# Second attention: exponential of the odd score banks taken on ScalarE, one head at a time, without the subtraction on VectorE

## The chip, the cores and the metric

The kernel runs on one core of a Trainium2 chip. The metric is the device time of one execution in microseconds. Before the change the median of three runs is 614.45 us (612.88, 614.45 and 617.3).

## The reference, cut to what matters

The whole program is two adaptive-layer-norm blocks on eight samples of 256 tokens with 128 channels: an attention with local and latent heads, a mixture-of-experts layer, a second attention, and a feed-forward layer with quantised operands. The change touches the second attention alone:

```python
def _L1_attn_ref(x, Wq, Wk, Wv, Wo):      # 16 heads of 8 channels, window 64
    ...                                   # q, k, v: x @ W.T, split into heads
    qb = q.reshape(B, H, nb, W, D)        # blocks of 64 queries
    k2 = jnp.concatenate([kp, kb], axis=3)    # 128 keys: the block before and its own
    scores = jnp.einsum('bhnqd,bhnkd->bhnqk', qb, k2) * scale
    scores = jnp.where(mask[None, None], scores, -1e30)
    p = jax.nn.softmax(scores, axis=-1)
    out = jnp.einsum('bhnqk,bhnkd->bhnqd', p, v2)
    return out.transpose(0, 2, 1, 3).reshape(B, T, C) @ Wo.T
```

A softmax subtracts from each row of scores its largest one and then takes the exponential. The sum of a row comes out of a column of ones in V, and the division by it is done later.

## The kernel before, in words

The function `attention1` (line 836) is written as one program for each engine, with semaphores between them. It goes through the eight samples b = 0..7. Each sample has eight slots k = 0..7, and `spell` (line 88) writes the slots out one after the other: every engine runs its own slot function for (b, k), strictly in that order. The engines therefore meet only at semaphores, and on one engine nothing overtakes.

A sample has two tiles of 128 tokens, t = 0 and 1. Slots 0 to 3 are the first tile and slots 4 to 7 the second; this text calls them the first and the second **half** of a sample. In each half the scores lie in four PSUM banks, p = 0..3, of 128 rows by 512 columns: four heads with 128 keys each. There are 64 such banks in all, 32 with an odd p.

What happens to bank k (its p is k mod 4):

- TensorE writes the mask into the bank by a matmul (`mask_bank`, line 1094, matmul at L1097). Masks 0 to 2 of the next half are issued in slots 1 to 3 (4 slots ahead of their use); mask 3 is issued at the start of the half that it belongs to, directly ahead of the scores. A mask waits until its bank has been read in the half before.
- TensorE adds the scores of all four banks in one go (`scores`, L1106, 16 matmuls, one signal at their end).
- VectorE takes the maximum of each head (L957, `tensor_reduce`, into `nmax`) and subtracts it (L959) while it writes the scores to `prob` in SBUF. The signal is `s_shift`. That subtraction is the last read of the bank, so the masks wait for `s_shift`.
- ScalarE takes the exponential of `prob` in place (L1034, 128x512), signal `s_prob`.
- TensorE transposes it two slots later (`turn`, L1115, four transposes into `bankT`), and ScalarE copies the result to `pT` (`store_probs`, L1020). In slot k ScalarE first copies bank k-2 and then takes the exponential of bank k.
- TensorE multiplies with V in slots 2 and 6 (`values`, L1131).

In between, further jobs share two PSUM banks (`JOBS`, line 840): T (transposed tokens; copied by ScalarE to `hT` at L1004) in slot 0, KQ (L1072, copied at L1007) and CT (L1086, copied at L1014) in slot 1, Y (L1091) in slot 2, LT (L1081) in slot 4, V (L1076, copied at L1011) in slot 5. ScalarE copies `OL` at L1038 in slot 3. On VectorE `combine_rows` (L1232, L1236) stands in slot 1 behind a fetch by DMA that GpSimd issues (L1223), `gate_y` (L973) and `stats_of` (L945, L949) in slot 3, `ff_stats` (L159, L164) in slot 6 and `combine` (L965, L967) in slot 7. GpSimd spreads the keys after the KQ copy (L903) and then mixes rows into x (L1244, L1247), for which `stats_of` waits.

Of the kernel before, what the change touches and what calls it, by code (L numbers as in the profile page):

```python
# [5 lines left out]
ALU = mybir.AluOpType  # L6
ACT = mybir.ActivationFunctionType
# [4 lines left out]
AX = mybir.AxisListType.X  # L12

P = 128
# [31 lines left out]
def wait(eng, sem, value):  # L46

    if isinstance(value, int) and value <= 0:
        return
    eng.wait_ge(sem, value)  # L50


def settle(eng):

    eng.nop(nofuse=True)
# [27 lines left out]
def has(b, lo, hi):  # L83

    return not isinstance(b, int) or lo <= b < hi
# [69 lines left out]
def ff_stats(nc, dve, m, b):  # L155
    stats, mv = m["ff_stats"], m["ff_mv"]
    wait(dve, m["s_ff_rstd"], b)
    for t in range(T):
        last = nc.vector.bn_stats(stats[:, t, :], m["x"][:, T * b + t, :])  # L159
    last.then_inc(m["s_ff_stats"], 1)  # L160
    dve.wait_ge(m["s_ff_stats"], b + 1)
    settle(dve)
    for t in range(T):
        last = nc.vector.bn_aggr(mv[:, t, :], stats[:, t, :])  # L164
    last.then_inc(m["s_ff_mv"], 1)
# [670 lines left out]
def attention1(nc, m):  # L836

    W, KW, NU = 64, 128, 8
# [3 lines left out]
    with ExitStack() as ctx:  # L842
        def sb(name, shape, dt=F32):
            return ctx.enter_context(nc.sbuf_tensor(f"b_{name}", shape, dt))

        def pb(name):
            return ctx.enter_context(nc.psum_tensor(f"b_{name}", [P, 512], F32))

        def sem(name):
            return ctx.enter_context(nc.semaphore(f"b_{name}"))  # L850
# [7 lines left out]
        V_sb = [sb(f"V{k}", [P, 16 + 4 * H * VB]) for k in range(2)]  # L858
        V = [v[:, 16:16 + 4 * H * VB].rearrange("p (g e) -> p g e", e=VB) for v in V_sb]
        prob = sb("prob", [P, 4, 512])  # L860
        nmax = sb("nmax", [P, 2, 4])
        pT = sb("pT", [P, NU, 512])
        OL = sb("OL", [P, 512])
        rec = sb("rec", [P, T * H])
# [6 lines left out]
        bankS = [pb(f"S{p}") for p in range(4)]  # L871
# [5 lines left out]
        s_scores, s_shift, s_prob, s_tr, s_pT, s_pv, s_OL = [sem(n) for n in [  # L877
            "scores_ready", "shifted", "probs_ready", "probs_transposed", "pT_ready", "pv_done", "O_read"]]
# [58 lines left out]
        @block.vector  # L937
        def _(dve):
            link = m["dve_chain"] = Chain(dve, m["dve_chain"].sem, m["dve_chain"].n)

            def stats_of(b):
                wait(dve, s_xn, b - 1)
                dve.wait_ge(m["s_mix"], b + 1)
                for t in range(T):
                    last = nc.vector.bn_stats(stats[:, t, :], x[:, T * b + t, :])  # L945
                link(last)
                settle(dve)
                for t in range(T):
                    last = nc.vector.bn_aggr(mv[:, t, :], stats[:, t, :])  # L949
                last.then_inc(s_mv, 1)  # L950

            def softmax_shift(n, b, k):
                p = k % 4
                dve.wait_ge(s_scores, 2 * b + k // 4 + 1)
                s3 = bankS[p][:].rearrange("p (h k) -> p h k", h=4)
                mx = nmax[:, p % 2, :]
                link(nc.vector.tensor_reduce(mx, s3, AX, ALU.max))  # L957
                wait(dve, s_tr, n - 3)
                nc.vector.tensor_tensor(prob[:, p, :].rearrange("p (h k) -> p h k", h=4), s3,  # L959
                                        mx.unsqueeze(2).to_broadcast([P, 4, KW]), ALU.subtract).then_inc(s_shift, 1)  # L960

            def combine(b):
                dve.wait_ge(filled["LT"], b + 1)
                o = bank_of["LT"][:].rearrange("p (g e) -> p g e", e=16)
                link(nc.vector.reciprocal(rec[:], o[:, :, 8]))  # L965
                wait(dve, filled["CT"], b)
                nc.vector.tensor_tensor(comb[:], o[:, :, 0:8], rec[:].unsqueeze(2).to_broadcast([P, T * H, HD]), ALU.mult)\  # L967
                    .then_inc(read["LT"], 1)

            def gate_y(b):  # L970
                dve.wait_ge(filled["Y"], b + 1)
                dve.wait_ge(s_x, b + 1)
                nc.vector.tensor_tensor(yg[:], bank_of["Y"][:, 0:256].rearrange("p (t c) -> p t c", t=T),  # L973
                                        rows[:, 0, b, :].unsqueeze(1).to_broadcast([P, T, C]), ALU.mult).then_inc(read["Y"], 1)

            def slot(b, k, par):
                if has(b, 0, B):
                    softmax_shift(NU * b + k, b, k)
                if k == 1 and has(b, 0, B - 2):
                    combine_rows(nc, dve, link, m, b + 2)  # L980
                if k == 3 and has(b - 2, 0, B):
                    gate_y(b - 2)
                if k == 3 and has(b, 0, B - 2):
                    stats_of(b + 2)
                if k == 6 and has(b - 2, 0, B - 1):
                    dve.wait_ge(s_x, b)
                    ff_stats(nc, dve, m, b - 2)
                if k == 7 and has(b - 1, 0, B):
                    combine(b - 1)

            def prologue():
                combine_rows(nc, dve, link, m, 1)
                stats_of(1)

            spell(dve, NU, slot, prologue)

        @block.scalar
        def _(act):
            def evacuate(b, par, name):
                bank = bank_of[name]  # L1000
                act.wait_ge(filled[name], b + 1)
                if name == "T":
                    wait(act, filled["V"], b)
                    last = nc.scalar.activation(hT[:, PAD:PAD + T * P], bank[:, 0:T * P], ACT.Identity,  # L1004
                                                bias=modT[:, 1, 0, bass.ds(b, 1)], scale=modT[:, 1, 1, bass.ds(b, 1)])
                elif name == "KQ":
                    last = nc.scalar.copy(KQ[par][:].rearrange("p a k -> p (a k)"), bank[:])  # L1007
                elif name == "V":
                    if isinstance(b, int) and b == 0:
                        act.wait_ge(s_ones, 1)  # L1010
                    last = nc.scalar.copy(V[par][:, :, 0:HD], bank[:].rearrange("p (g d) -> p g d", d=HD))  # L1011
                elif name == "CT":
                    wait(act, filled["Y"], b)
                    last = nc.scalar.copy(combT[:], bank[:, 0:256].rearrange("p (t q) -> p t q", t=T))  # L1014
                last.then_inc(read[name], 1)

            def store_probs(n, half, u):
                act.wait_ge(s_tr, n + 1)
                wait(act, s_pv, half - 1)
                nc.scalar.copy(pT[:, u, :], bankT[:]).then_inc(s_pT, 1)  # L1020

            def slot(b, k, par):
                if isinstance(b, int) and b == B and k == 7:
                    act.wait_ge(m["s_ff_rstd"], 1)
                    for t in range(T):
                        nc.scalar.activation(m["first_xn"][:, t, :], x[:, t, :], ACT.Identity, bias=m["ff_shift"][:, t:t + 1],
                                             scale=m["ff_rstd"][:, t:t + 1])
                if k < 2 and has(b - 1, 0, B):
                    store_probs(NU * b + k - 2, 2 * b - 1, NU + k - 2)
                if k >= 2 and has(b, 0, B):  # L1030
                    store_probs(NU * b + k - 2, 2 * b + (k - 2) // 4, k - 2)
                if has(b, 0, B):
                    act.wait_ge(s_shift, NU * b + k + 1)
                    nc.scalar.activation(prob[:, k % 4, :], prob[:, k % 4, :], ACT.Exp).then_inc(s_prob, 1)  # L1034
                if k == 3 and has(b - 1, 0, B):
                    act.wait_ge(s_pv, 2 * b)
                    wait(act, filled["LT"], b - 1)
                    nc.scalar.copy(OL[:], bankO[:]).then_inc(s_OL, 1)  # L1038
                for at, name, db in JOBS:
                    if at == k and has(b + db, 0, B) and name not in ("LT", "Y"):  # L1040
                        evacuate(b + db, (par + db) % 2, name)

            def prologue():
                nc.scalar.activation(warm[:], m["mhalf"][:], ACT.Exp)

            spell(act, NU, slot, prologue)

        @block.tensor
        def _(pe):
# [43 lines left out]

            def mask_bank(b, t, p):
                mask = m["maskb"][:, 128 + 128 * t:256 + 128 * t].unsqueeze(1).to_broadcast([P, 4, KW])
                wait(pe, s_shift, NU * b + 4 * t - 4 + p + 1)
                nc.tensor.matmul(bankS[p][:], identb[:], mask, start=True, stop=False)  # L1097

            def scores(b, t, par):
# [938 lines left out]
```

## Time and profile before

| | us |
|---|---|
| median of three runs | 614.45 |
| the profiled execution, its own time | 613.45 |
| its span, first to last instruction | 611.6 |
| second attention: first score maximum to the first maximum of the last half | 374.70 to 501.12 |

The span is what the trace covers; 1.85 us of the execution lie outside it. Over the whole span TensorE is busy for 67%, VectorE for 60%, ScalarE for 42% and GpSimd for 49%. The second attention is about a quarter of it. Times in the rows are microseconds from the start of the span.

### The profile page before, as it was taken

To read this page: it belongs to the slowest core of one execution; us is meant where nothing else is said; L and a number is where in the kernel's file an instruction comes from. 1 tells how busy PE (TensorE), PEld (TensorE's weight loads), DVE (VectorE), ACT (ScalarE), POOL (GpSimd) and SP (SyncE) were. 2 spreads that over 40 slices of the span, in tenths; PEclk is the share of its full clock that TensorE was granted. 3 is DMA by queue.
4 is the path that set the end of the run, shared out by engine and by line. 5 is a ranking of instruction groups with operands and counts; after the bars stand their busy time and mean duration, and the time that the engine had idled before them with its cause. 6 is when DMAs were issued, how large, how long until landed. Compare 5 with 4: busy or idle time off the path is not lost. (4 is left out here: it accounts for less than half of the span.)

```text
span 611.6 us, 14263 instructions
## 1 busy us (share of the span) xinstructions
PE 409.3 (67%) x5030; PEld 302.2 (49%) x5030; DVE 365.9 (60%) x865; ACT 257.1 (42%) x523; POOL 297.7 (49%) x565
## 2 busy tenths in 40 slices
PE   4686889998737100499998035788888884557673
PEld 4344556665526000499998022455565553334443
DVE  3353667777546810167674113787888783699993
ACT  1144556665602010366663012566766663422220
POOL 2774566775127477211110467566777212446531
PEclk9987999999955555599999555899999998678996
DMA  6789200000021011122221000000000000000000
GB/s 183 278 295 422 123 3 2 0 1 3 2 91 49 24 50 51 57 71 78 80 73 52 22 18 18 18 15 15 15 15 19 2 2 1 2 1 18 9 18 26
DMA packets 26174, 33.98 MB, mean 56 GB/s; under 512 B 3440, under 2 KB 21376, under 8 KB 25344
## 3 DMA queue, kind: packets, MB, share of 16 engines
q1 hardware_dynamic: 22976, 28.71, 13.7%
q0 software_dynamic: 2048, 4.20, 2.5%
q8 instruction: 36, 0.59, 0.4%
q10 hardware_dynamic: 1088, 0.26, 0.2%
q14 instruction: 26, 0.21, 0.1%
HBM read 17.65 MB, written 15.52 MB: 54 GB/s over the span
## 5 line engine op out<-in xcount | busy, mean ns | idle before, releaser
L957 DVE TENSOR_REDUCE b_nmax<-b_S 128x4 f32<-128x512 f32 x64 | 43.4, 678 | 20.4 <-PE b_S L1106 20.4
L1034 ACT ACTIVATE b_prob<-b_prob 128x512 f32<-128x512 f32 x64 | 40.5, 632 | 24.7 <-DVE b_prob L959 24.5
L1020 ACT COPY b_pT<-b_T 128x512 f32<-128x512 f32 x64 | 37.3, 582 | 26.2 <-PE b_T L1115 26.1
L1115 PE MATMUL b_T<-con,b_prob 128*128 128x128 f32 x256 | 40.8, 283 | 11.0 <-ACT b_pT L1020 11.0
L1574 ACT ACTIVATE e_hid<-e_H,b1T 128x256 f32<-128x256 f32 x92 | 36.2, 477 | 25.9 <-PE e_H L1644 25.9
L1365 POOL COPY e_w<-w 128x512 f32 x23 | 14.1, 619 | 65.9 <-PE e_Y L1655 65.9
L446 POOL COPY a_V<-a_vtok 32x128 f32<-32x128 f32 (+1 forms) x128 | 36.6, 286 | 18.4 <-ACT a_gz L633 13.2
L959 DVE TENSOR_TENSOR b_prob<-b_S,b_nmax 128x512 f32<-128x512 f32 x64 | 44.2, 691 | 2.2
L1115 PEld LDWEIGHTS b_T<-con,b_prob 128*128 128x128 f32 x256 | 29.1, 143 | 32.5 <-ACT b_prob L1034 16.3
L1655 PE MATMUL e_Y<-e_w,e_hid 128*128 128x128 f32 x368 | 44.7, 275 | 0.0
L1655 PEld LDWEIGHTS e_Y<-e_w,e_hid 128*128 128x128 f32 x368 | 42.8, 192 | 0.0
L662 ACT ACTIVATE a_prob<-a_prob 128x512 f32<-128x512 f32 x48 | 30.3, 631 | 25.4 <-DVE a_prob L528 25.1
L1358 POOL DMA_INDIRECT expert_rows<-e_hrow,gidx x32 | 31.6, 988 | 18.7 <-issue 18.7
L1223 POOL DMA_INDIRECT pair_rows<-expert_rows,place x32 | 33.2, 1037 | 14.2 <-issue 7.0
L526 DVE TENSOR_REDUCE a_nmax<-a_S 128x8 f32<-128x512 f32 x48 | 32.6, 679 | 10.5 <-PE a_S L765 10.5
L1635 PE MATMUL e_X<-con,e_rows_in 128*128 128x128 f32 x46 | 9.3, 286 | 43.2 <-DMA e_rows_in<-expert_rows 42.1
L528 DVE TENSOR_TENSOR a_prob<-a_S,a_nmax 128x512 f32<-128x512 f32 x48 | 33.2, 691 | 6.7 <-PE a_T L785 3.2
L652 ACT COPY a_pT<-a_T 128x512 f32<-128x512 f32 x48 | 28.1, 586 | 19.4 <-PE a_T L785 18.8
L785 PE MATMUL a_T<-con,a_prob 128*128 128x128 f32 x192 | 30.8, 283 | 2.5 <-ACT a_pT L652 1.4
L1939 PE MATMUL q_gu<-q_wguT,q_hqT 128*128 128x352 f32 x64 | 28.1, 598 | 6.3 <-DVE q_u L1849 4.0
L1097 PE MATMUL b_S<-maskb,identb 128*128 128x512 bf16 x64 | 24.9, 410 | 7.1 <-DVE b_prob L959 6.9
L1494 DVE CAST e_hT0h<-e_X 128x256 fp32r<-128x256 f32 x12 | 5.0, 418 | 39.5 <-PE e_X L1635 39.5
(329 smaller groups left out, 1111.8 us busy)
## 6 DMA issues: line engine op xcount, KB each, us to landing
expert_rows<-w SPq DMA_DIRECT2D x4, 2048.0 KB, 14.8
e_rows_in<-expert_rows SPq DMA_DIRECT2D x23, 128.0 KB, 2.2
expert_rows<-e_y SPq DMA_DIRECT2D x23, 128.0 KB, 1.8
rows<-modulation SPq DMA_DIRECT2D x1, 2048.0 KB, 9.9
w<-in_L_ffn_W SPq DMA_DIRECT2D x1, 2048.0 KB, 15.4
gates<-modulation SPq DMA_DIRECT2D x2, 512.0 KB, 4.8
e_rows<-modulation SPq DMA_DIRECT2D x1, 1024.0 KB, 4.7
out<-x SPq DMA_DIRECT2D x8, 128.0 KB, 1.8
```

Source lines behind the costliest of these rows:

```text
L446: last = nc.gpsimd.tensor_copy(V[par][row:row + W, windows[0]::J, :, 9 * r:9 * r + 8], src[:, 0:len(windows), :, r, :])
L526: link(nc.vector.tensor_reduce(mx, s3, AX, ALU.max))
L528: nc.vector.tensor_tensor(prob[:, r, :].rearrange("p (h k) -> p h k", h=8), s3, mx.unsqueeze(2).to_broadcast([P, 8, 64]), ALU.subtract).th ...
L957: link(nc.vector.tensor_reduce(mx, s3, AX, ALU.max))
L959: nc.vector.tensor_tensor(prob[:, p, :].rearrange("p (h k) -> p h k", h=4), s3, mx.unsqueeze(2).to_broadcast([P, 4, KW]), ALU.subtract).th ...
L1020: nc.scalar.copy(pT[:, u, :], bankT[:]).then_inc(s_pT, 1)
L1034: nc.scalar.activation(prob[:, k % 4, :], prob[:, k % 4, :], ACT.Exp).then_inc(s_prob, 1)
L1115: last = nc.tensor.transpose(bankT[:, P * i:P * i + P], prob[:, r, P * i:P * i + P], ident)
L1223: nc.gpsimd.indirect_dma_start(m["pair_rows"][:, k, t, :], None, m["row_dram"], bass.IndirectOffsetOnAxis(m["place"][:, k, t:t + 1], 0), b ...
L1358: nc.gpsimd.indirect_dma_start(m["row_dram"], bass.IndirectOffsetOnAxis(m["gidx"][:, k, mt:mt + 1], 0), hrow[:, mt, :], None, bounds_check ...
L1574: nc.scalar.activation(hid[j % 2][:, c, :], bankH[2 * (j % 2) + c // 2][:, SLOTS * (c % 2):SLOTS * (c % 2) + SLOTS], ACT.Gelu_apprx_tanh, ...
L1655: last = nc.tensor.matmul(bankY[j % 2][:, C * t:C * t + C], hid[j % 2][:, c, P * t:P * t + P], w2s[j % NW][:, c, :], start=c == 0, stop=c ...
```

## The change

In banks with an odd p the subtraction on VectorE goes away. VectorE reduces with `negate=True`, so that `nmax` holds the negated maximum, and signals `s_shift` from the reduction. ScalarE reads the scores from the PSUM bank and takes exp(score + bias) with that value as bias. A bias is one number for each row and each head has its own maximum, so there are four instructions of 128x128 in place of one of 128x512. The bank's last reader is then ScalarE, so the next mask of an odd bank waits for `s_prob`. Even banks stay as they were. `nmax` grows from two to four sets.

```diff
-        nmax = sb("nmax", [P, 2, 4])
+        nmax = sb("nmax", [P, 4, 4])
...
-                mx = nmax[:, p % 2, :]
+                mx = nmax[:, p, :]
+                if p % 2 == 1:
+                    wait(dve, s_prob, n - 3)
+                    nc.vector.tensor_reduce(mx, s3, AX, ALU.max, negate=True).then_inc(s_shift, 1)
+                    return
                 link(nc.vector.tensor_reduce(mx, s3, AX, ALU.max))
...
                     act.wait_ge(s_shift, NU * b + k + 1)
-                    nc.scalar.activation(prob[:, k % 4, :], prob[:, k % 4, :], ACT.Exp).then_inc(s_prob, 1)
+                    if k % 2 == 1:
+                        wait(act, s_tr, NU * b + k - 3)
+                        for h in range(4):
+                            last = nc.scalar.activation(prob[:, k % 4, KW * h:KW * h + KW], bankS[k % 4][:, KW * h:KW * h + KW], ACT.Exp,
+                                                        bias=nmax[:, k % 4, h:h + 1])
+                        last.then_inc(s_prob, 1)
+                    else:
+                        nc.scalar.activation(prob[:, k % 4, :], prob[:, k % 4, :], ACT.Exp).then_inc(s_prob, 1)
...
-                wait(pe, s_shift, NU * b + 4 * t - 4 + p + 1)
+                wait(pe, s_prob if p % 2 == 1 else s_shift, NU * b + 4 * t - 4 + p + 1)
```

## Rows read from the trace of the kernel before

**Rows 1.** Stretch, us: busy PE, PEld, DVE, ACT, POOL (instructions), clock, DMA, GB/s:

```profile
444.56:453.43 8.87, 7.52 (x116) 5.18 (x116) 7.32 (x17) 6.35 (x12) 6.76 (x13) 1.00 0.08 19
453.43:461.10 7.67, 6.54 (x113) 4.28 (x112) 6.51 (x17) 5.03 (x9) 5.48 (x10) 1.00 0.07 17
```

**Rows 2.** Timeline of VectorE: start, us, instruction, [idle before <-what ended it].

```profile
444.56 0.69 DVE L957 TENSOR_REDUCE b_nmax<-b_S 128x4 f32<-128x512 f32 x1 [0.88 <-PE b_S L1106]
...
458.81 0.69 DVE L959 TENSOR_TENSOR b_prob<-b_S,b_nmax 128x512 f32<-128x512 f32 x1
...
461.10 0.69 DVE L957 TENSOR_REDUCE b_nmax<-b_S 128x4 f32<-128x512 f32 x1 [0.88 <-PE b_S L1106]
```

**Rows 3.** Timeline of TensorE, both halves of sample 4:

```profile
451.37 0.68 PE L1097 MATMUL b_S<-maskb,identb 128*128 128x512 bf16 x2
451.98 1.11 PE L1106 MATMUL b_S<-b_Kz,b_KQ 32*64 32x512 f32 x16
...
459.55 0.39 PE L1097 MATMUL b_S<-maskb,identb 128*128 128x512 bf16 x1 [0.81 <-DVE b_prob L959]
459.87 1.11 PE L1106 MATMUL b_S<-b_Kz,b_KQ 32*64 32x512 f32 x16
```

**Rows 4.** Timeline of ScalarE, sample 4:

```profile
447.46 0.64 ACT L1034 ACTIVATE b_prob<-b_prob 128x512 f32<-128x512 f32 x1
448.38 0.59 ACT L1007 COPY b_KQ<-b_J 128x512 f32<-128x512 f32 x1 [0.28 <-PE b_J L1072]
...
451.57 0.59 ACT L1020 COPY b_pT<-b_T 128x512 f32<-128x512 f32 x1 [0.62 <-PE b_T L1115]
452.06 0.63 ACT L1034 ACTIVATE b_prob<-b_prob 128x512 f32<-128x512 f32 x1
...
458.57 0.59 ACT L1020 COPY b_pT<-b_T 128x512 f32<-128x512 f32 x1 [0.28 <-PE b_T L1115]
459.53 0.63 ACT L1034 ACTIVATE b_prob<-b_prob 128x512 f32<-128x512 f32 x1 [0.38 <-DVE b_prob L959]
```

**Rows 5.** Timeline of ScalarE: four biased activations of the experts; two of first_xn.

```profile
265.03 1.57 ACT L1574 ACTIVATE e_hid<-e_H,b1T 128x256 f32<-128x256 f32 x4 [1.20 <-PE e_H L1644]
...
511.46 0.88 ACT L1026 ACTIVATE first_xn<-x,ff_shift,ff_rstd 128x128 f32<-128x128 f32 x2
```

**Rows 6.** Groups of ScalarE by form: busy us, mean ns | idle before.

```profile
L1020 ACT COPY b_pT<-b_T 128x512 f32<-128x512 f32 x64 | 37.3, 582 | 26.2 <-PE b_T L1115 26.1
...
L1014 ACT COPY b_combT<-b_J 128x256 f32<-128x256 f32 x8 | 3.0, 374 | 2.9 <-PE b_J L1086 2.9
```

**Rows 7.** Timeline of ScalarE: bank 3 in halves that differ from sample 4's.

```profile
383.75 0.57 ACT L1020 COPY b_pT<-b_T 128x512 f32<-128x512 f32 x1
...
393.30 0.63 ACT L1034 ACTIVATE b_prob<-b_prob 128x512 f32<-128x512 f32 x1
...
401.10 0.63 ACT L1034 ACTIVATE b_prob<-b_prob 128x512 f32<-128x512 f32 x1
...
500.06 0.63 ACT L1034 ACTIVATE b_prob<-b_prob 128x512 f32<-128x512 f32 x1
```

**Rows 8.** Timeline of VectorE: first maximum of the halves that bound the sum.

```profile
387.21 0.69 DVE L957 TENSOR_REDUCE b_nmax<-b_S 128x4 f32<-128x512 f32 x1 [1.97 <-PE b_S L1106]
...
394.36 0.69 DVE L957 TENSOR_REDUCE b_nmax<-b_S 128x4 f32<-128x512 f32 x1 [1.77 <-PE b_S L1106]
...
493.89 0.69 DVE L957 TENSOR_REDUCE b_nmax<-b_S 128x4 f32<-128x512 f32 x1 [0.88 <-PE b_S L1106]
...
501.12 0.69 DVE L957 TENSOR_REDUCE b_nmax<-b_S 128x4 f32<-128x512 f32 x1 [1.52 <-PE b_S L1106]
```

**Rows 9.** Timeline of TensorE, sample 0 at its half clock:

```profile
384.56 0.61 PE L1097 MATMUL b_S<-maskb,identb 128*128 128x512 bf16 x1 [0.93 <-DVE b_prob L959]
385.09 2.01 PE L1106 MATMUL b_S<-b_Kz,b_KQ 32*64 32x512 f32 x16
```

**Rows 10.** Busy time as in Rows 1, in a stretch of the first attention:

```profile
40.00:50.00 10.00, 6.71 (x206) 4.52 (x204) 8.72 (x17) 5.32 (x11) 7.48 (x24) 0.99 0.80 308
```

## The prediction

> **What bounds the kernel now.** I read the page's busy times first, then busy times by half of a sample, then the timelines of the three engines through one steady sample, and last the rows of the halves that differ. In sample 4 VectorE is busy for 7.32 + 6.51 = 13.83 of 16.54 us (84%), TensorE for 85% and ScalarE for 69% [rows 1]. Nobody is full, so the turn of the halves has to be followed.
>
> The reader is to see what happens at a seam. VectorE starts its last subtraction (bank 3) at 458.81 and ends it at 459.50 [rows 2]. TensorE, idle for 0.81 us on just that, starts mask 3 at 459.55 and the scores at 459.87; they take 1.11 [rows 3]. VectorE, idle meanwhile, starts the next first maximum at 461.10 [rows 2]. From "bank 3 is free" to the next half's first maximum it is thus 461.10 - 459.50 = **1.60 us**, in which VectorE has nothing new to reduce. The other seam, at 453.43, hangs less on VectorE: masks 2 and 3 go out together at 451.37 [rows 3]. So what releases bank 3, and when, sets the length of a half.
>
> ScalarE doesn't stand in this loop now. It starts the exponential of bank 3 at 452.06 in the first half and at 459.53 in the second [rows 4], later than the subtraction needs to be done. In the first half it has just copied bank 1 (451.57, after 0.62 us idle for the transpose), in the second bank 5 (458.57, after 0.28 us idle) [rows 4]. That order is fixed.
>
> **What one odd exponential costs.** Before: one 128x512 with 0.63 us [rows 4]. After: four of 128x128 out of PSUM with a bias from SBUF. The trace doesn't show this form. Nearest are four biased activations out of PSUM of 256 columns each, 1.57 us together [rows 5]. A copy of 512 columns takes 0.582 and one of 256 takes 0.374 [rows 6]: 0.208 for 256 columns, 0.104 for 128. Four pieces shorter by 0.104 each: 1.57 - 0.42 = **1.15 us** from first start to signal. The next ScalarE instruction can start some 0.09 us before that end (instructions on it overlap by that much: below), so the engine is taken for about 1.06 us against about 0.53 before. Bounds: below, the old instruction cut to 128 columns is 0.63 - 3 x 0.104 = 0.32, and at an overlap of 0.10 (the copy at 451.57 has 0.59, the next starts 0.49 on [rows 4]) four take 0.32 + 3 x 0.22 = 0.98. Above, two activations of 128x128 with both scale and bias by pointer take 0.88 [rows 5], thus 0.49 for one and 0.39 for each further one: 0.49 + 3 x 0.39 = 1.66. I take 1.15, as that row has the same source, one pointer and four in a row.
>
> The Trainium skill ("ScalarE: Activation LUTs", What ACT_TABLE_LOAD costs) gives an activation with a bias by pointer 280 ns and 0.833 ns for each column, with 93 ns of overlap; an estimate by that page is 4 x 0.387 - 3 x 0.093 = 1.27 us. By it the sum below would be 0.12 higher for each of 15 seams, 1.8 us in all.
>
> **VectorE** loses 32 subtractions of 0.69 us [rows 2], 22 us of busy time. That is a gain only where VectorE ends the wait. The wider `nmax` and the two added waits (on `s_prob` ahead of an odd maximum, on `s_tr` ahead of an odd exponential) cost nothing: the bank was masked only after that `s_prob`, and the copy ahead on ScalarE already waited for a later transpose. Masks of bank 1 now wait for its exponential: that starts at 447.46 [rows 4] and would end at 448.61, while TensorE, with the KQ, CT and V products on its way, is a slot past that mask only at 451.37 [rows 3]; this is hidden, and would cost only if the exponential ended beyond some 450. No DMA is added or moved.
>
> **First half of a steady sample.** Bank 3 is now released by the end of its exponential. ScalarE reaches that after the copy of bank 1, 452.06 - 444.56 = 7.50 us after the first maximum [rows 2, 4]. What leads there is not touched: the longer exponential of bank 1 (447.46 + 1.06 = 448.52) delays the KQ copy from 448.38 by 0.14 [rows 4] and the CT copy after it, but the transposes stand behind other TensorE work, and ScalarE still has its 0.62 us of idle time to absorb it. So the half lasts 7.50 + 1.15 + 1.60 = **10.25 us** against 8.87 [rows 1]: +1.38. GpSimd's chain behind KQ, on which `stats_of` hangs, moves by 0.14 and falls below this. What is queued behind TensorE's wait for mask 3: the scores, the transposes, the rest of its half.
>
> **Second half.** The copy of bank 5 starts 458.57 - 453.43 = 5.14 us after the half's first maximum [rows 1, 4]. That maximum will start closer behind the scores (0.12 us, as at 461.10 behind 459.87 + 1.11; now, at 453.43, it is 0.34 behind 451.98 + 1.11 [rows 3], held back by VectorE's other work), which makes TensorE's share 0.22 later: 5.36. Then 0.48 for the copy's place in the queue (451.57 to 452.06 [rows 4]), 1.15 and 1.60: **8.59 us** against 7.67 [rows 1]: +0.92. VectorE delivers bank 7's maximum well ahead. A steady sample thus goes from 16.54 to 18.84 us.
>
> **The sum.** From 387.21 to 501.12 lie seven second halves (samples 0 to 6) and seven first ones (1 to 7), 113.91 us now [rows 8]. New:
> - Sample 0's second half: the exponential of its last bank at 393.30, 6.09 after 387.21 [rows 7, 8], so 6.09 + 2.75 = 8.84. Six more at 8.59: 51.54.
> - Sample 1's first half: 401.10 - 394.36 = 6.74 [rows 7, 8], 9.49. Five steady ones (samples 2 to 6): 51.25. Sample 7's: 500.06 - 493.89 = 6.17, 8.92.
>
> Together 130.04, so +16.1. In sample 2 a fetch now holds VectorE up; the later schedule hides that, and 10.25 stands. Before 387.21: ScalarE's copy at 383.75 [rows 7], plus 0.47, plus 1.15 is 385.37 against mask 3 at 384.56 [rows 9] less 0.05, +0.9. After 501.12 no mask waits any more and VectorE's saving helps a little, -0.2. Sum **+16.8**, on the profiled execution's own 613.45: **630.3**. That execution is 1.0 below the median of the runs, within their spread; I say **630**.
>
> With 0.98 for the four the 15 seams give 0.17 less each: 627.7. With 1.66 they give 0.51 more each, 7.7, and the copies behind bank 5's exponential come 0.35 later in seven halves, 2.5: 640.5.
>
> **Rivals.**
> 1. **Faster, VectorE was the bound** (chance 0.04). Every half shortens by its two subtractions, which advance VectorE by 0.61 each (its next instruction starts 0.08 before their end). 32 x 0.61 = 19.5 us: 594. The Trainium skill ("Perfetto Trace Analysis", Identifying the Most-Contended Engine) says to optimise the engine with the highest occupancy first, among VectorE, ScalarE and GpSimd here VectorE. The rival decides if ScalarE gets to bank 3's exponential as soon as the maximum is there and finishes it before TensorE asks. For it: the 0.81 us of TensorE idle on VectorE [rows 3]. Against it: ScalarE arrives at 452.06 and 459.53 behind a transpose, not behind VectorE alone, and TensorE isn't ready for mask 3 before 451.37 in the first half anyway.
> 2. **No change** (0.10). The exponential of bank 3 gets its turn early, 1.15 us on ScalarE replace two subtractions of 0.61 on VectorE, and the loop is as long as it was: 613. This needs the copy ahead of it to come earlier. ScalarE idles 0.62 us ahead of that copy in the first half and 0.28 in the second [rows 4], all of it on TensorE's transposes; even without it that is less than the 1.38 and 0.92.
> 3. **The clock falls too** (0.04). TensorE now stands still for some 1.5 us at each seam. In sample 0 at half clock the scores take 2.01 instead of 1.11 and a mask 0.61 for 0.39 [rows 3, 9], 1.1 more on the seam and about as much in the transposes: some 2 x 16 = 32 us, 662. Against it: in the first attention, TensorE 67% busy, the granted clock is 0.99 [rows 10], and after the change it would be 14.06 of 18.84, 75%.
>
> My forecast has 0.82. The range 618 to 641 takes in the bounds of the piece cost and, below, part of the gains that I hold to be hidden; it leaves out both far cases and most of no change. A measurement of this kernel tells about 1% (6 us) from no change. Slower by over 1%: 0.82 + 0.04 = 0.86, within 0.10, faster 0.04.
>
> **What would show it.** Right: odd exponentials as four rows of about 0.37 us, 1.15 together; ScalarE's copy of bank 1 still about 7.0 us after the first maximum, mask 3 directly behind the end of bank 3's exponential with ScalarE as the releaser, a steady sample of 18.8 us, VectorE idle for over 2 us at the seam; clock 1.00. Wrong: mask 3 released by VectorE or by nothing; a steady sample under 17 us; ScalarE starting bank 3's exponential directly on VectorE's maximum; pieces of 0.5 us or more.

## The result, and the profile after

The changed kernel takes 633.48 us (median of 4 runs, 633.0 to 634.43); the kernel before took 615.75 in the same comparison (612.88 to 617.3). The ratio is 1.0295 with a 95% interval of 1.025 to 1.0341: slower by 3%. The forecast was 630, in a range of 618 to 641, and a chance of 0.86 for slower. The profiled execution takes 633.0 with a span of 631.2, 19.55 more than the one before; 16.8 were forecast. By the medians the change costs 17.7 us. The forecast started from 613.45, the time of the one profiled execution before, and the median before is 615.75 here; that alone is 2.3 of the 3.5 us between 630 and 633.48.

I read the changed kernel as the one before: first the busy time in the two halves of a steady sample. Columns are the stretch in us, then the busy time of TensorE, its weight loads, VectorE, ScalarE and GpSimd with instruction counts, the granted clock, DMA share and GB/s.

```profile
454.42:464.66 10.24, 7.38 (x114) 4.96 (x114) 6.03 (x15) 7.07 (x18) 6.03 (x14) 1.00 0.03 9
464.66:473.26 8.60, 6.76 (x114) 4.58 (x114) 5.17 (x12) 5.86 (x15) 6.45 (x11) 1.00 0.08 23
```

A sample lasts 18.84 us against 16.54 [rows 1], with VectorE busy for 11.20 instead of 13.83. The engine that was relieved is now idle for 7.6 us a sample, and the sample is 2.3 us longer. The timelines show where (start, duration, instruction, and in brackets the idle time ahead of it and what ended it). TensorE:

```profile
461.23 0.38 PE L1108 MATMUL b_S<-maskb,identb 128*128 128x512 bf16 x1
463.12 0.39 PE L1108 MATMUL b_S<-maskb,identb 128*128 128x512 bf16 x1 [1.51 <-ACT b_prob L1041]
463.44 1.11 PE L1117 MATMUL b_S<-b_Kz,b_KQ 32*64 32x512 f32 x16
...
471.72 0.39 PE L1108 MATMUL b_S<-maskb,identb 128*128 128x512 bf16 x1 [1.51 <-ACT b_prob L1041]
```

ScalarE of the changed kernel, ahead of the same two seams:

```profile
461.43 0.59 ACT L1024 COPY b_pT<-b_T 128x512 f32<-128x512 f32 x1 [1.19 <-PE b_T L1126]
461.92 1.15 ACT L1041 ACTIVATE b_prob<-b_S,b_nmax 128x128 f32<-128x128 f32 x4
...
470.04 0.59 ACT L1024 COPY b_pT<-b_T 128x512 f32<-128x512 f32 x1 [0.28 <-PE b_T L1126]
470.52 1.15 ACT L1041 ACTIVATE b_prob<-b_S,b_nmax 128x128 f32<-128x128 f32 x4
```

VectorE of the changed kernel, bank 3's maximum and the next two first maxima:

```profile
458.72 0.68 DVE L959 TENSOR_REDUCE b_nmax<-b_S 128x4 f32<-128x512 f32 x1
...
464.66 0.69 DVE L961 TENSOR_REDUCE b_nmax<-b_S 128x4 f32<-128x512 f32 x1 [1.18 <-PE b_S L1117]
...
473.26 0.69 DVE L961 TENSOR_REDUCE b_nmax<-b_S 128x4 f32<-128x512 f32 x1 [3.22 <-PE b_S L1117]
```

VectorE has bank 3's maximum at 459.40. ScalarE begins to use it 2.52 us later, at 461.92, because the copy of bank 1 stands ahead of it and waits for a transpose until 461.43. Its four pieces end at 463.07, mask 3 starts at 463.12, and the next half's first maximum at 464.66: 1.59 us behind the end of bank 3, as at the seam before the change, where it was 1.60 [rows 2, 3]. Before, TensorE waited 0.81 us there on VectorE [rows 3]; now it waits 1.51 us on ScalarE, at both seams. By groups of instructions (busy us, mean ns) ScalarE shows:

```profile
L1041 ACT ACTIVATE b_prob<-b_S,b_nmax 128x128 f32<-128x128 f32 x128 | 36.8, 378 | 0.0
L1045 ACT ACTIVATE b_prob<-b_prob 128x512 f32<-128x512 f32 x32 | 20.7, 647 | 15.4 <-DVE b_prob L963 15.4
```

Where the 19.6 us between the two spans come from, all from the first maxima of the halves (first one at 374.70 before, 374.14 after):

| stretch | before | after | difference | forecast |
|---|---|---|---|---|
| up to the first maximum (code unchanged) | 374.70 | 374.14 | -0.56 | 0 |
| sample 0, first half | 12.51 | 13.39 | +0.88 | +0.9 |
| sample 0, second half | 7.15 | 11.12 | +3.97 | +1.69 |
| the 13 halves after it | 106.76 | 121.21 | +14.45 | +14.44 |
| last half, to the feed-forward's first instruction | 19.38 | 18.98 | -0.40 | -0.2 |
| the feed-forward layer (code unchanged) | 91.10 | 92.36 | +1.26 | 0 |

### The profile page after: what moved, and what is told of

Same layout as the page of the kernel before. It is cut to its first block and busy times, and to the rows that moved or that the text cites. A ratio compares the mean times of both kernels' runs of the same rounds, so it can differ in the third digit from the quotient of the medians.

```text
span 631.2 us, 14357 instructions
## 1 busy us (share of the span) xinstructions
PE 410.8 (65%) x5030; PEld 303.5 (48%) x5030; DVE 344.8 (55%) x833; ACT 270.4 (43%) x619; POOL 297.3 (47%) x565
## 5 line engine op out<-in xcount | busy, mean ns | idle before, releaser
L961 DVE TENSOR_REDUCE b_nmax<-b_S 128x4 f32<-128x512 f32 x32 | 22.0, 687 | 49.3 <-PE b_S L1117 49.3
L1041 ACT ACTIVATE b_prob<-b_S,b_nmax 128x128 f32<-128x128 f32 x128 | 36.8, 378 | 0.0
L903 POOL TENSOR_SCALAR b_Kz<-b_KQ,con 128x256 f32<-128x256 f32 x32 | 15.0, 484 | 33.9 <-ACT b_KQ L1011 33.8
L785 PEld LDWEIGHTS a_T<-con,a_prob 128*128 128x128 f32 x192 | 21.5, 142 | 12.4 <-issue 7.4
```

The source lines that it names most:

```text
L785: last = nc.tensor.transpose(bankT[:, P * i:P * i + P], prob[:, r, P * i:P * i + P], ident)
L1041: last = nc.scalar.activation(prob[:, k % 4, KW * h:KW * h + KW], bankS[k % 4][:, KW * h:KW * h + KW], ACT.Exp, bias=nmax[:, k % 4, h:h + 1])
```

## Experiments

Two theories stand against each other. By the **seam theory** a half's length is set by when bank 3 is free, and the change moved that from VectorE's queue into ScalarE's, behind a copy. By the **load theory** the added work on ScalarE costs by itself: the 32 odd exponentials take 36.8 us of it in place of 32 x 0.63 = 20.2, 16.6 us more. A third, that VectorE's lost work was worth something which other losses hide, is tested too. All ratios are to the kernel before, on the same chip as the run.

**Bank 3 alone** (`e1_bank3_only`).

```diff
-                if p % 2 == 1:
+                if p == 3:
...
-                    if k % 2 == 1:
+                    if k % 4 == 3:
...
-                wait(pe, s_prob if p % 2 == 1 else s_shift, NU * b + 4 * t - 4 + p + 1)
+                wait(pe, s_prob if p == 3 else s_shift, NU * b + 4 * t - 4 + p + 1)
```

> The new path for bank 3 alone (16 banks); bank 1 is subtracted on VectorE as before. Seam theory (a half's length is set by when bank 3 is free, and ScalarE frees it later than VectorE did): first half 7.50 + 1.15 + 1.60 = 10.25 us, second 8.59, a steady sample 18.84, the same as with both odd banks; time 633 us, within 2 of the changed kernel, some 17 to 18 us above the kernel before. Load theory (ScalarE's added work is what costs, half of it removed here): half the loss, about 625 us.

Measured 634.4 us, ratio 1.032 (1.0286 to 1.0355). With half of the added ScalarE work the whole loss is there. The steady halves are 10.24 and 8.47. TensorE's timeline in this kernel, and ScalarE's copy of bank 5:

```profile
461.63 0.39 PE L1108 MATMUL b_S<-maskb,identb 128*128 128x512 bf16 x1 [1.50 <-ACT b_prob L1041]
461.94 1.11 PE L1117 MATMUL b_S<-b_Kz,b_KQ 32*64 32x512 f32 x16
...
470.10 0.39 PE L1108 MATMUL b_S<-maskb,identb 128*128 128x512 bf16 x1 [1.50 <-ACT b_prob L1041]
```

```profile
468.41 0.58 ACT L1024 COPY b_pT<-b_T 128x512 f32<-128x512 f32 x1 [0.36 <-PE b_T L1126]
```

The load theory has fallen here. The second half is 0.13 us shorter than with both banks (8.60). The copy of bank 5 starts 5.24 us after this half's first maximum (463.17), where the changed kernel has 5.38 (470.04 - 464.66). I put that down to bank 5's four pieces, which keep ScalarE longer ahead of the copies that follow; this is read from the timelines and not tested by itself.

**Bank 1 alone** (`e2_bank1_only`): the same edit with `p == 1` and `k % 4 == 1`.

> The new path for bank 1 alone (16 banks); bank 3 is subtracted on VectorE as before. Seam theory: bank 3 is free again at the end of its subtraction, so no loss; one subtraction less in each half shortens the second half by up to 0.61 us to 7.06, the first stays at 8.87 to 9.01 since statistics behind GpSimd hold it; a steady sample of about 16.1 against 16.54, time 3 us below the kernel before (ratio 0.995). Load theory: half the loss, 625 us.

Measured 612.72 us, ratio 0.9944 (0.9916 to 0.9972): the same amount of work moved, and the kernel is a little faster than before, by under 1%. The profiled execution is the slowest of its eleven, 618.80 us; it reached its first maximum late (379.12 us, where the kernel before has 374.70), and only its halves are used here. The second halves from sample 1 on are 6.88 to 7.17 us; the first ones 8.98 to 9.19 in samples 3 to 5. VectorE's timeline:

```profile
452.62 0.48 DVE L1243 TENSOR_SCALAR blend<-pair_rows,share 128x128 f32<-128x128 f32 x2 [1.80 <-DMA pair_rows<-expert_rows,place]
...
457.14 0.49 DVE L945 BATCH_NORM_STATS2 b_stats<-x 128x6 f32<-128x128 f32 x2 [0.41 <-POOL x L1258]
```

In the first half VectorE's saving turns into waits on the fetch that GpSimd issues (1.80 us) and on GpSimd's mixing (0.41).

**One piece in place of four** (`e3_one_piece`), to price the splitting apart from the move. This kernel leaves out the subtraction of the maximum in the odd banks; VectorE still computes it.

```diff
-                        for h in range(4):
-                            last = nc.scalar.activation(prob[:, k % 4, KW * h:KW * h + KW], bankS[k % 4][:, KW * h:KW * h + KW], ACT.Exp,
-                                                        bias=nmax[:, k % 4, h:h + 1])
+                        last = nc.scalar.activation(prob[:, k % 4, :], bankS[k % 4][:], ACT.Exp)
```

> Both odd banks as in the change, but the exponential is one 128x512 instruction out of the bank without a bias: the maximum is left out of the odd banks (row sums divide by the same values, scores are small). Seam theory: the exponential of bank 3 takes 0.63 instead of 1.15 us, so each half is 0.52 shorter: 9.73 and 8.07, a steady sample 17.80; time 625.5 us, still 9 to 10 us above the kernel before, because the release still stands behind ScalarE's copy. If the four pieces were the whole cause, the time would be that of the kernel before, 615 to 617.

Measured 625.57 us, ratio 1.0153 (1.0113 to 1.0192). The steady halves are 9.69 and 7.97; the exponential is this group:

```profile
L1040 ACT ACTIVATE b_prob<-b_S 128x512 f32<-128x512 f32 x32 | 19.3, 603 | 0.0
```

So 8 to 9 of the 18 us are the four pieces (1.15 against 0.60 at each seam). The remaining 9 to 10 stay when the pieces are gone; that they are the place in ScalarE's queue is what the next kernel tests.

**Bank 3's exponential first** (`e4_bank3_first`), which keeps the work and changes the place (the lines without a sign are only indented further).

```diff
+                def stores():
                     if k < 2 and has(b - 1, 0, B):
                         store_probs(NU * b + k - 2, 2 * b - 1, NU + k - 2)
                     if k >= 2 and has(b, 0, B):
                         store_probs(NU * b + k - 2, 2 * b + (k - 2) // 4, k - 2)
+                def exponential():
                     if has(b, 0, B):
...
+                for step in (exponential, stores) if k % 4 == 3 else (stores, exponential):
+                    step()
```

> The change, with ScalarE's order turned round in slots 3 and 7: the exponential of bank 3 ahead of the copy of the bank two slots back. The amount of work is the same as in the change. Seam theory: bank 3 is free at about 5.70 + 1.15 = 6.85 us in the first half and 6.1 in the second; the first half is then held by GpSimd's chain and the statistics (about 9.0), the second is 7.7; a steady sample 16.7, time 617 us, within 1% of the kernel before. Load theory: 633 us, as the change.

Measured 621.82 us, ratio 1.0116 (1.008 to 1.0152). Some 60% of the loss is gone with the same work, so the place in the queue is a cause, as the seam theory says; but 617 was expected. The second halves are as expected (7.69 to 7.79). The first ones are 8.99 to 9.31 in samples 2 to 5 (9.0 expected). They show what is late next, and two paths end together. VectorE waits for the fetch and with it comes bank 3's maximum, so that TensorE gets bank 3 at 456.31, after a wait of 0.40 where the changed kernel has 1.51; and VectorE waits 1.45 us for GpSimd's mixing, so that its statistics end only just ahead of the next first maximum at 457.85.

```profile
452.02 0.48 DVE L1247 TENSOR_SCALAR blend<-pair_rows,share 128x128 f32<-128x128 f32 x2 [1.30 <-DMA pair_rows<-expert_rows,place]
...
455.11 1.14 ACT L1043 ACTIVATE b_prob<-b_S,b_nmax 128x128 f32<-128x128 f32 x4
...
456.31 0.39 PE L1112 MATMUL b_S<-maskb,identb 128*128 128x512 bf16 x1 [0.40 <-ACT b_prob L1043]
...
456.95 0.48 DVE L945 BATCH_NORM_STATS2 b_stats<-x 128x6 f32<-128x128 f32 x2 [1.45 <-POOL x L1262]
...
457.85 0.69 DVE L961 TENSOR_REDUCE b_nmax<-b_S 128x4 f32<-128x512 f32 x1
```

From the first maximum to the last half's first one this kernel takes 130.64 us (before 126.42); of the 4.22 us more, 0.45 are in sample 0's first half and 2.46 in its second one, at half clock (below). The rest of the 5 us above what was expected lies outside this stretch.

**VectorE given its work back** (`e5_vector_load`).

```diff
                     nc.vector.tensor_reduce(mx, s3, AX, ALU.max, negate=True).then_inc(s_shift, 1)
+                    nc.vector.tensor_tensor(idle[:, 0, :], m["rows1"][:, 0, 0:4, :].rearrange("p b c -> p (b c)"), m["rows1"][:, 1, 0:4, :].rearrange("p b c -> p (b c)"), ALU.subtract)
```

> The change, with VectorE given back the work it lost: behind each of the 32 odd maxima a subtraction of 128x512 on scratch data in SBUF, which nobody waits for. Seam theory: VectorE has 3 us of idle time at one seam and over 1 at the other, so the halves stay 10.24 and 8.60 and the time stays 633.5 within 2. If VectorE's lost work had been worth something (the rival in which it bounds the kernel), up to 32 x 0.61 = 19 us more.

Measured 634.94 us, ratio 1.0313 (1.0264 to 1.0361); halves 10.24 and 8.60. Its VectorE timeline:

```profile
470.64 0.68 DVE L961 TENSOR_TENSOR b_idle<-rows 128x512 f32<-128x512 f32 x1
...
473.67 0.69 DVE L963 TENSOR_REDUCE b_nmax<-b_S 128x4 f32<-128x512 f32 x1 [1.62 <-PE b_S L1119]
```

The added instructions of 0.68 us only eat idle time: the wait at the seam is 1.62 instead of 3.22, its end doesn't move. In the changed kernel the 22 us taken off VectorE are worth nothing that these runs can tell.

**ScalarE given the added work, in the kernel before** (`e6_scalar_load`).

```diff
                     nc.scalar.activation(prob[:, k % 4, :], prob[:, k % 4, :], ACT.Exp).then_inc(s_prob, 1)
+                    if k % 2 == 1:
+                        for h in range(2):
+                            nc.scalar.activation(idle[:, 0, KW * h:KW * h + KW], m["con"][:, K_ID:K_ID + KW], ACT.Exp,
+                                                 bias=m["mhalf"][:, h:h + 1])
```

> The kernel before, with ScalarE given the added work of the change and nothing else: behind each of the 32 odd exponentials two activations of 128x128 with a bias on scratch data, which nobody waits for. Bank 3 is still freed by VectorE. Seam theory: a half's length doesn't change, time 615 to 617, ratio 1.00. Load theory (a busier ScalarE is the cause): most of the 18 us loss, 630 or more.

Measured 617.14 us, ratio 1.0027 (0.9997 to 1.0058). The pair takes 0.58 us of ScalarE's queue each time (453.72 to 454.30), a little more than the change adds (1.01 in place of 0.53), and moves a steady sample from 16.54 to 16.73:

```profile
453.19 0.63 ACT L1035 ACTIVATE b_prob<-b_prob 128x512 f32<-128x512 f32 x1
453.72 0.68 ACT L1038 ACTIVATE b_idle<-con,mhalf 128x128 f32<-128x128 f32 x2
454.30 0.57 ACT L1043 COPY b_OL<-b_O 128x512 f32<-128x512 f32 x1
```

**Bank 1 alone, and the mixing ahead of the keys** (`e7_bank1_mix_first`), an attempt to use what the others showed. On top of bank 1 alone:

```diff
-                if k == 2 and has(b + 1, 0, B):
-                    spread_keys(b + 1, 1 - par)
                 if k == 2 and has(b, 0, B - 2):
                     mix_rows(nc, pool, link, m, b + 2)
+                if k == 2 and has(b + 1, 0, B):
+                    spread_keys(b + 1, 1 - par)
```

> The new path for bank 1 alone, and on GpSimd in slot 2 the mixing of rows into x ahead of the spreading of keys, so that VectorE's statistics in slot 3 come earlier. Seam theory: the first half is then no longer held at 9.0 by the statistics but by TensorE at about 8.6, the second stays about 7.1; a steady sample 15.7 to 15.8 against 16.54; time 609 to 610 against 615 before (ratio 0.990). If the statistics don't hold the first half, it is as with bank 1 alone: 612.7, ratio 0.994.

Measured 612.05 us, ratio 0.993 (0.99 to 0.996). A ratio of 0.990 was expected, or 0.994 if the statistics don't hold the first half. The wait on GpSimd's mixing is gone from VectorE and the second half is 6.98, but the first is 9.10, not 8.6, in the sample shown; the fetch holds it now:

```profile
445.80 0.48 DVE L1243 TENSOR_SCALAR blend<-pair_rows,share 128x128 f32<-128x128 f32 x2 [1.70 <-DMA pair_rows<-expert_rows,place]
...
451.18 0.69 DVE L961 TENSOR_REDUCE b_nmax<-b_S 128x4 f32<-128x512 f32 x1 [0.52 <-PE b_S L1117]
```

It beats both kernels, but not bank 1 alone beyond the intervals. Where the fetch is less late (sample 2, a wait of 0.71) its first half is 8.56, as expected.

**Masks repeated in sample 0** (`e8_masks_repeated`), for the row of the table that missed.

```diff
+                if b == 0 and k == 3:
+                    mask = m["maskb"][:, 256:384].unsqueeze(1).to_broadcast([P, 4, KW])
+                    for _ in range(4):
+                        nc.tensor.matmul(bankS[2][:], identb[:], mask, start=False, stop=False)
```

> The change, and in sample 0 alone, slot 3, the mask matmul of bank 2 is added four more times (zero where a key counts), so that TensorE is busy while it waits for bank 3. It tells what the second half of sample 0 costs beyond the seam: 11.12 us where the sum had 8.84. Clock theory (the half clock lasted to 393 us here, to 387 before): the granted clock comes back to full earlier in that half, which then lasts 9 to 10 us, time 1 to 2 us below the change. Rival (the 2.3 us are a wait on another engine): the half stays at 11.1 with the clock at full.

Measured 630.51 us, ratio 1.024 (1.0189 to 1.0291), against 1.0295 for the change; the two intervals overlap. On the same chip the kernel with VectorE given its work back, whose steady halves are those of the change, took 632.92 to 635.73 us in four runs, and this kernel 629.35 to 632.65. In the profiled executions sample 0's second half falls from 11.12 to 8.60 us (9 to 10 were expected) and its first half from 13.39 to 12.19. The added matmuls fill 1.03 us of TensorE's gap ahead of mask 3; 0.93 us of waiting are left:

```profile
383.93 1.03 PE L1168 MATMUL b_S<-maskb,identb 128*128 128x512 bf16 x4
```

Busy times (columns as above) of the kernel before, of the changed kernel and of this one, in this order:

```profile
385.00:390.00 5.00, 4.23 (x32) 2.26 (x32) 2.96 (x7) 1.90 (x5) 3.24 (x8) 0.72 0.00 0
390.00:395.00 5.00, 5.00 (x101) 3.15 (x100) 3.16 (x5) 3.38 (x8) 3.65 (x4) 1.00 0.19 43
```

```profile
385.00:390.00 5.00, 4.23 (x25) 1.84 (x25) 2.44 (x4) 1.11 (x2) 3.52 (x7) 0.50 0.02 3
390.00:395.00 5.00, 5.00 (x82) 4.24 (x81) 1.43 (x3) 3.33 (x8) 2.86 (x3) 0.61 0.18 52
```

```profile
385.00:390.00 5.00, 3.35 (x33) 2.11 (x34) 2.71 (x6) 2.54 (x8) 3.32 (x8) 1.00 0.00 0
390.00:395.00 5.00, 3.49 (x86) 2.37 (x92) 1.32 (x3) 4.15 (x12) 3.56 (x4) 1.00 0.18 43
```

## Why the prediction was right, and where it missed

**The exponential's cost** was 1.15 us by the e_hid rows [rows 5, 6], and it is 1.15 in the trace (4 pieces; 378 ns each, about 0.26 apart). By the page "ScalarE: Activation LUTs" of the Trainium skill (What ACT_TABLE_LOAD costs) it would have been 1.27, an estimate; the measurement is 0.12 lower, and the nearest row was the better source.

**The first half** was put at 10.25 and is 10.24, **the second** at 8.59 and is 8.60. Sample 1's first half (9.49) and sample 7's (8.92) came out to the hundredth. All 13 halves together are 121.21 us against 121.20. The release of bank 3 by ScalarE, the fixed 1.60 us behind it and the copy's place at 7.0 us are as argued; with bank 3 alone the loss is complete, without it there is none, and this is shown by experiment. The statement that bank 1's masks are hidden holds. In the second half the hundredths are partly luck: the copy of bank 5 was forecast at 5.36 and came at 5.38, but with bank 3 alone it comes at 5.24, only 0.10 later than before the change. So TensorE's later work is worth 0.10 and not the 0.22 of the forecast, and the other 0.14 come with bank 5's own exponential, for which the sum has no term in this half.

**The fetch.** That "the later schedule hides that" held in the changed kernel: from sample 1 on VectorE waits on no fetch.

**The step that failed** is one term of the sum, sample 0's second half: 8.84 forecast, 11.12 measured. I kept the clock of the trace before. There the rows of 385 to 390 us have 0.72: TensorE ran at its lower level (1.2 GHz, 0.50) up to about 387.8 us and in full from there. In the changed kernel they have 0.50, and 0.61 from 390 to 395: the lower level up to about 393.9. So the transposes and products of that half ran at the lower clock. In both traces the clock had come back to full before (at about 381.0 and 380.3 us) and fell again inside TensorE's gap ahead of mask 3: a gap of 0.93 us on VectorE before the change [rows 9], and of 1.79 us on ScalarE in the changed kernel, where the clock fell at about 383.7:

```profile
382.69 0.39 PE L1108 MATMUL b_S<-maskb,identb 128*128 128x512 bf16 x1 [1.15 <-DVE b_prob L963]
384.87 0.61 PE L1108 MATMUL b_S<-maskb,identb 128*128 128x512 bf16 x1 [1.79 <-ACT b_prob L1041]
```

With four more matmuls in that gap the clock stays at 1.00, in the one execution profiled, and the half lasts 8.60 us, as long as a steady second half, and 0.24 below the term. Rival 3 had the clock fall at every seam. It did not in the steady halves, whose rows say 1.00 with waits of 1.51 us; what cost time here is that a low clock, which the kernel before has in this sample too, lasted longer.

How much of the 2.3 us belongs to the change stays open. With bank 3 alone, one piece, and VectorE given its work back this half took 10.64, 10.46 and 10.68 us; there the clock didn't fall in the gap but was low from ahead of the first maximum to 392 to 394 us. With bank 1 alone, where no seam is longer, the half took 8.96 and 8.86 us in the two profiled executions, and the later ones 7.0. So the clock comes back late in executions of those kernels too, and why it comes back when it does no run here shows.

**Left open.** 1.26 us of the 19.6 are in the feed-forward layer and -0.56 ahead of the second attention, in code that isn't changed. From the last half's first maximum to the end of the span the ten profiled executions take between 110.5 us (before) and 113.1 (ScalarE loaded); for the changed kernel 111.3. I take it for scatter of single executions; an effect of the change is not shown there, nor is it ruled out. It is also why the bank-1 kernels are judged by their intervals.

**The rivals.** "Faster, VectorE was the bound": VectorE was busy for 84% of a steady sample, more than ScalarE (69%) and GpSimd (74%), and relieving it by 22 us of busy time made the kernel slower; the same work added back cost nothing. With bank 1 alone, which doesn't touch the release of bank 3, half of that relief is worth 0.6%. The Trainium skill ("Perfetto Trace Analysis", Identifying the Most-Contended Engine) says to optimise the engine with the highest occupancy first. By that rule this change would have gained; here it lost 3%. "No change" needed ScalarE to be early; in the changed kernel it is 2.52 us late. Turned round by hand, with bank 3's exponential first, it brings the ratio to 1.0116 and not to 1.

## What to carry to other kernels

When an operation is moved off a busy engine, look at what its completion releases and at what stands ahead of its new place in an in-order queue: here VectorE was relieved of 22 us, and the last read of one PSUM bank moved behind a copy that itself waits for a transpose, and became four instructions. Together that cost 18 us, 8 to 9 of them by the four pieces and the rest by the place. Find the one buffer whose release starts the next round and keep that release on the engine that reaches it first; other buffers may move. Price such a loop at its seam (from release to next start, read once) and multiply; the busy shares alone would have given the wrong sign.

## What the runs showed of the hardware

- In sample 0 the changed kernel had the lower clock from about 383.7 to 393.9 us; it fell inside a gap of 1.79 us on TensorE, and the second half lasted 11.12 us. With 1.03 us of mask matmuls in the gap the clock stayed full, in the one execution profiled, and it lasted 8.60. In steady samples waits of 1.51 us at each seam left the clock at 1.00.
- An exponential of 128x512 without a bias takes 603 ns out of PSUM (one piece) and 632 ns out of SBUF (the kernel before); split into four of 128x128 out of PSUM with a bias it takes 1150 ns.
